# Powers of minus one half in the node stage: from VectorE's Newton steps to GpSimd

**Profile.** One profiled execution on the slowest core, in us unless ns is written; L12 is line 12 of the kernel. 1 busy time (PEld: TensorE's weight loads), 2 busy tenths in 40 slices (PEclk: granted clock), 3 DMA queues, 4 the chain that ended last, 5 costly groups with the idle time before them and its releaser, 6 DMA issues. The chain is left out here.

```text
span 2428.6 us, 47825 instructions
## 1 busy us (share of the span) xinstructions
PE 2261.5 (93%) x15564; PEld 1772.0 (73%) x15564; DVE 1992.2 (82%) x4785; ACT 1650.4 (68%) x3212; POOL 1453.5 (60%) x1427
## 2 busy tenths in 40 slices
PE   8979999999999999999999996689999999999973
PEld 4479999999999999999999985144455554555542
DVE  4869999999999989989999999998888863536664
ACT  2168888888888889898998886367777641112233
POOL 0056777777666566555555551367666754777773
PEclk9989999999999999999999998799999999999996
DMA  7366666666666666656656552345666626776652
GB/s 234 135 186 191 188 190 190 192 188 177 175 176 176 176 176 188 188 173 183 190 179 185 176 169 84 98 133 144 169 165 168 171 68 199 266 255 202 210 161 82
DMA packets 276204, 422.37 MB, mean 174 GB/s; under 512 B 127666, under 2 KB 198596, under 8 KB 273908
## 3 DMA queue, kind: packets, MB, share of 16 engines
q0 software_dynamic: 90368, 281.11, 39.2%
q1 hardware_dynamic: 170076, 116.99, 16.1%
q10 hardware_dynamic: 15512, 21.17, 2.5%
HBM read 354.78 MB, written 64.37 MB: 173 GB/s over the span
## 5 line engine op out<-in xcount | busy, mean ns | idle before, releaser
L870 POOL DMA_INDIRECT gathered<-p_table,src_t x784 | 817.4, 1043 | 579.4 <-issue 293.4
L870 POOL DMA_INDIRECT gathered<-hop_table,src_t x576 | 582.6, 1012 | 336.8 <-issue 156.4
L1039 PE MATMUL banks<-w_hi,hidden_hi 128*128 128x256 f32 x1568 | 461.6, 294 | 10.2 <-ACT banks L1420 9.8
L1039 PE MATMUL banks<-w_lo,hidden_hi 128*128 128x256 f32 x1568 | 442.3, 282 | 0.0
L1039 PE MATMUL banks<-w_hi,hidden_lo 128*128 128x256 f32 x1568 | 441.8, 282 | 0.0
L1535 ACT CAST counts<-banks 128x588 f32 (+4 forms) x460 | 309.5, 673 | 120.9 <-ACT counts L1535 54.6
L1903 DVE SCALAR_TENSOR_TENSOR hidden_lo<-banks,hidden_hi 128x512 fp32r<-128x512 f32 x392 | 268.5, 687 | 65.0 <-ACT hidden_hi L1406 62.4
L1039 PEld LDWEIGHTS banks<-w_hi,hidden_hi 128*128 128x128 f32 x1568 | 297.6, 190 | 19.2 <-ACT banks L1420 12.4
L1039 PEld LDWEIGHTS banks<-w_lo,hidden_hi 128*128 128x128 f32 x1568 | 298.5, 190 | 0.0
L1039 PEld LDWEIGHTS banks<-w_hi,hidden_lo 128*128 128x128 f32 x1568 | 297.8, 190 | 0.0
L1128 PE MATMUL banks<-parts,counts 128*128 128x512 f16 x980 | 292.4, 378 | 1.5 <-ACT counts L1535 1.4
(11 more groups left out here) (222 smaller groups left out, 5088.3 us busy)
## 6 DMA issues: line engine op xcount, KB each, us to landing
ea<-in_edge_attr SPq DMA_DIRECT2D x196, 128.0 KB, 3.3
counts_saved<-counts SPq DMA_DIRECT2D x16, 1568.0 KB, 9.6
ring<-counts_saved SPq DMA_DIRECT2D x16, 1568.0 KB, 8.7
gathered<-p_table,src_t POOLq DMA_INDIRECT x784
p_table<-p_t ACTq DMA_DIRECT2D x48, 256.0 KB, 2.0
gathered<-hop_table,src_t POOLq DMA_INDIRECT x576, 3.0
hop_table<-parts SPq DMA_DIRECT2D x10, 896.0 KB
x_saved<-x_room SPq DMA_DIRECT2D x7, 896.0 KB, 6.0
```

Of the source, the lines that this page charges most:

```text
L870: pool.indirect_dma_start(out=rows[:, n % slots, j, :], out_offset=None, in_=table[:, :], in_offset=bass.IndirectOffsetOnAxis(ap=src_t[:, ...
L1039: last = nc.tensor.matmul(banks[:, 4 + half, j % 2 * H:(j % 2 + 1) * H], lhs, rhs, start=False, stop=n == len(products) - 1, skip_group_ch ...
```

**Starting point.**

| what | before |
|---|---|
| median of 3 runs | 2427.97 us (2427.09 to 2428.72) |
| the profiled execution | 2430.64 us, span 2428.6 us |
| PE busy | 2261.5 us, 93% |
| DVE busy | 1992.2 us, 82%, 4785 instructions |
| ACT busy | 1650.4 us, 68% |
| POOL busy | 1453.5 us, 60%, 1427 instructions |
| mean granted TensorE clock | 0.972 |
| first gather of the edge stage starts | 128.06 us |
| last chunk's node pieces end | about 1525.8 us |

**Computes.**

```python
# edge network
ei = concatenate([x[src], edge_attr]); core = relu(ei @ W1 + b1) @ W2 + b2
gate = sigmoid(ei @ Wg + bg);          agg = segment_sum(gate * core, dst)
out = agg + x
out = (out - mean(out)) * rsqrt(var(out) + EPS) * gamma + beta
x = layernorm(x + out)                       # (v - mean) / sqrt(var + eps)
# convolution
deg = number of edges into the node + 1;     dinv = rsqrt(deg)
h = two hops of segment_sum(h[row] * dinv[row] * dinv[col], col)
x = layernorm(x + log_softmax(h @ W.T + b))
```

**Change tried.** VectorE's `newton` (a guess from the bits, three steps of three instructions) goes. Where it made 11 instructions for the first variance and the degree together, a copy of the degree's result, and 11 instructions for the second variance, GpSimd makes two `pow` instructions and later one, each of 128 x 7 elements against a tile of -0.5. A chunk has 45 pieces in place of 69. VectorE waits for `roots_made`; GpSimd waits for `node_work` and places its instructions in its list three groups behind the group whose slots hold the pieces that they read. The pieces of a chunk up to the second variance now spread over its groups but the last two, and the remaining ones fall into the last. GpSimd's gathers stand twice in its program, under a branch on the same flag (`fits`) as the other engines'.

```diff
--- before.py
+++ after.py
@@ -373,13 +373,12 @@
         w_2 = start_room[:, 2 * H2:3 * H2].rearrange("p (k n) -> p k n", k=KC)
         w_l_store = start_room[:, 3 * H2:3 * H2 + KC * H]
         hop_rows = start_room.bitcast(F16).rearrange("p (s j n) -> p s j n", s=HOP_SLOTS, j=TILES)
-        NODE_PIECES, OWN_ROWS = 6 * CHUNK + 27, 3
+        ROOTS_AT, NODE_PIECES, OWN_ROWS = (2 * CHUNK + 2, 6 * CHUNK + 3), 6 * CHUNK + 4, 3
         NODE_END = NODE_PIECES * NC + 2 * OWN_ROWS
         stats = at("stats", NODE_AT, [P, 2, CHUNK, 6])
         moments = at("moments", NODE_AT + 352, [P, 2, CHUNK, 2])
         squares = at("squares", NODE_AT + 480, [P, 2, CHUNK])
-        guess = at("guess", NODE_AT + 544, [P, 2, CHUNK])
-        term = at("term", NODE_AT + 608, [P, 2, CHUNK])
+        exponent = at("exponent", NODE_AT + 544, [P, CHUNK])
         deviation = at("deviation", 106880, [P, 2, 2, CHUNK])
         shift = at("shift", 106880 + 128, [P, 2, CHUNK])
 
@@ -393,7 +392,7 @@
         ea_turned ea_upper ea_ready hidden_product hidden_upper hidden_ready
         gate_product gate_seeded gate_ready core_seeded core_done msg_ready msg_upper msg_split0 msg_split1 hot_ready scattered agg_added
         slow_hot slow_scattered slow_added
-        node_work node_rows node_scaled counts_cleared w_l_stored final_loaded
+        node_work roots_made exponent_set node_rows node_scaled counts_cleared w_l_stored final_loaded
         slow_begun part_free
         codes_ready column_cleared built strip_ready evac_done column_added
         far_signed far_free far_ready far_spread far_hot far_gathered far_copied
@@ -529,6 +528,24 @@
         lower_at = [g + 2 for g in upper_at]
         stored_at = [g + 10 for g in upper_at]
         assert all(g % 2 == 0 for g in upper_at) and stored_at[-1] <= NG - 4 and begins[NC - 2] + CHUNK < NG
+
+        def piece_slots(c):
+
+            groups = begins[c + 1] - begins[c]
+            parts_of = ((0, groups - 2, 0, ROOTS_AT[1]), (groups - 1, groups, ROOTS_AT[1], NODE_PIECES))
+            ends = [0]
+            for start, end, piece, last in parts_of:
+                ends += [piece] * (6 * start + 1 - len(ends))
+                slots = 6 * (end - start)
+                ends += [piece + (last - piece) * (slot + 1) // slots for slot in range(slots)]
+            assert len(ends) == 6 * groups + 1 and ends[-1] == NODE_PIECES
+            return ends
+
+        node_slots = [piece_slots(c) for c in range(NC - 1)]
+
+        def roots_behind(c, n):
+
+            return begins[c] + (min(i for i, end in enumerate(node_slots[c]) if end >= ROOTS_AT[n]) - 1) // 6 + 3
 
         def rows_until(c):
 
@@ -883,10 +900,43 @@
             pool.wait_ge(S["w_l_stored"], 16)
             for n in range(P_SLOTS):
                 pool.wait_ge(S[f"p_stored{n}"], 16 * -(-(NB - n) // P_SLOTS))
-            for g in range(NG):
+            def gather_rows(g):
                 gather(p_table, gathered, 2, 0, "p_gathered", (("hidden_product", KC), ("gate_seeded", 2)), g)
                 if g in beta_at:
                     add_beta(beta_at.index(g))
+
+            def make_roots(c, n):
+
+                pool.wait_ge(S["node_work"], NODE_PIECES * c + ROOTS_AT[n])
+                if n == 0:
+                    wait_count(pool, S["node_rows"], CHUNK * (c - 1))
+                nc.gpsimd.tensor_tensor(deviation[:, c % 2, 0, :], squares[:, 0, :], exponent[:, :], ALU.pow).then_inc(
+                    S["roots_made"], 1)
+                if n == 0:
+                    nc.gpsimd.tensor_tensor(dinv[:, CHUNK * c:CHUNK * (c + 1)], squares[:, 1, :], exponent[:, :],
+                                            ALU.pow).then_inc(S["roots_made"], 1)
+
+            pool.wait_ge(S["fits_known"], 1)
+            nc.gpsimd.memset(exponent[:, :], -0.5).then_inc(S["exponent_set"], 1)
+            pool.wait_ge(S["exponent_set"], 1)
+            in_order = pool.value_load(fits[0:1, 0:1], min_val=0, max_val=1)
+            with pool.If(in_order):
+                for g in range(NG):
+                    gather_rows(g)
+                    for c in range(NC - 1):
+                        for n in range(2):
+                            if roots_behind(c, n) == g:
+                                make_roots(c, n)
+                for c in range(NC):
+                    for n in range(2):
+                        if c == NC - 1 or roots_behind(c, n) >= NG:
+                            make_roots(c, n)
+            with pool.Else():
+                for g in range(NG):
+                    gather_rows(g)
+                for c in range(NC):
+                    for n in range(2):
+                        make_roots(c, n)
 
             pool.wait_ge(S["hop_stored0"], 16 * all_copies)
             for g in range(DENSE, NG):
@@ -1981,27 +2031,6 @@
 
                 dve.wait_ge(S["node_work"], NODE_PIECES * c + q + 1)
 
-            def newton(c, q, first, table, of):
-
-                n = q - first
-                worked(c, q - 1)
-                if n == 0:
-                    return nc.vector.tensor_single_scalar(term[:, 0:of, :].bitcast(I32), table.bitcast(I32), 1,
-                                                          ALU.arith_shift_right)
-                if n == 1:
-                    return nc.vector.tensor_scalar(guess[:, 0:of, :].bitcast(I32), term[:, 0:of, :].bitcast(I32), -1.0,
-                                                   1597463007.0, ALU.mult, ALU.add)
-                if n % 3 == 2:
-                    return nc.vector.tensor_tensor(term[:, 0:of, :], guess[:, 0:of, :], guess[:, 0:of, :], ALU.mult)
-                if n % 3 == 0:
-                    return nc.vector.scalar_tensor_tensor(out=term[:, 0:of, :], in0=term[:, 0:of, :], scalar=-0.5, in1=table,
-                                                          op0=ALU.mult, op1=ALU.mult)
-                if n == 10 and of == 2:
-                    wait_count(dve, S["node_rows"], CHUNK * (c - 1))
-                to = deviation[:, c % 2, 0:of, :] if n == 10 else guess[:, 0:of, :]
-                return nc.vector.scalar_tensor_tensor(out=to, in0=term[:, 0:of, :], scalar=1.5, in1=guess[:, 0:of, :],
-                                                      op0=ALU.add, op1=ALU.mult)
-
             def node_piece(c, q):
 
                 L = CHUNK
@@ -2018,12 +2047,7 @@
                     return nc.vector.tensor_scalar(squares[:, 0, :], moments[:, 0, :, 1], EPS, None, ALU.add)
                 if q == 1:
                     return nc.vector.tensor_scalar(squares[:, 1, :], agg[:, tiles, H], 1.0, None, ALU.add)
-                if q < 13:
-                    return newton(c, q + 2 * L, 2 * L + 2, squares[:, :, :], 2)
-                if q == 13:
-                    worked(c, 2 * L + 12)
-                    return nc.vector.tensor_copy(dinv[:, tiles], deviation[:, c % 2, 1, :])
-                q -= 14
+                q -= 2
                 n, j = q // L, q % L
                 if n == 0:
                     rows = agg[:, L * c + j, 0:H]
@@ -2033,33 +2057,32 @@
                 if n == 1:
                     if j == 0:
                         dve.wait_ge(S["beta_added"], CHUNK * (c + 1))
-                    worked(c, 2 * L + 14 + j)
+                        dve.wait_ge(S["roots_made"], 3 * c + 2)
+                    worked(c, 2 * L + 2 + j)
                     return nc.vector.scalar_tensor_tensor(out=rows, in0=agg[:, L * c + j, 0:H],
                                                           scalar=deviation[:, c % 2, 0, j:j + 1], in1=rows, op0=ALU.mult, op1=ALU.add)
                 if n == 2:
-                    worked(c, 3 * L + 14 + j)
+                    worked(c, 3 * L + 2 + j)
                     return nc.vector.bn_stats(stats[:, 1, j, :], rows)
                 if n == 3:
-                    worked(c, 4 * L + 14 + j)
+                    worked(c, 4 * L + 2 + j)
                     return nc.vector.bn_aggr(moments[:, 1, j, :], stats[:, 1, j, :])
                 q -= 4 * L
                 if q == 0:
-                    worked(c, 6 * L + 13)
+                    worked(c, 6 * L + 1)
                     return nc.vector.tensor_scalar(squares[:, 0, :], moments[:, 1, :, 1], EPS, None, ALU.add)
-                if q < 12:
-                    return newton(c, q + 6 * L + 14, 6 * L + 15, squares[:, 0:1, :], 1)
-                if q == 12:
-                    worked(c, 6 * L + 25)
+                if q == 1:
+                    dve.wait_ge(S["roots_made"], 3 * c + 3)
                     return nc.vector.scalar_tensor_tensor(out=shift[:, c % 2, :], in0=moments[:, 1, :, 0],
                                                           scalar=-1.0, in1=deviation[:, c % 2, 0, :], op0=ALU.mult, op1=ALU.mult)
-                q -= 13
+                q -= 2
                 n, j = q // OWN_ROWS, q % OWN_ROWS
                 rows = x3[:, L * c + j, :]
                 if n == 0:
-                    worked(c, 6 * L + 26)
```

(6 more changed lines are left out.)

**Effect.** The kernel needs nearly the same time, 0.38% more.

The change makes the kernel slower: median 2437.49 us (2434.32 to 2441.07, 6 runs) against 2427.94 us (2426.56 to 2431.16, 6 runs), a ratio of 1.0038, 95% interval 1.0027 to 1.0049. The profiled execution has a span of 2435.9 us against 2428.6, so the two traces explain 7.3 us; the medians lie 9.5 us apart.

What follows compares the result with a forecast made beforehand. TensorE was taken to bound the edge stage, busy 634.68 of 650 us. Last chunk -3.6, start +1.3 and VectorE's relief -3 summed to -5.3 us, rounded to 2423 us, range 2415 to 2431 us.

Steps and rivals of the forecast that it cites:

- twelve short pauses should be absorbed: Edge stage: GpSimd, 362 us busy in 650, has slack and gathers run nearly two groups ahead, so its pauses cost nothing.
- late gathers at twelve waits: Edge stage: GpSimd's waits make each next gather about 1.5 us late; 18 us lost against 6 won, about 2440 us; slower 0.13.
- The chance of 0.13 for slower: Whole kernel: slower 0.13, against 0.47 for faster by over 0.2% and 0.40 for within 0.2%.
- The relief of VectorE inside the edge stage: Six chunks inside the edge stage: VectorE is spared some 29 us (144 times 0.2 us), of which 3 us are won.
- the cap by TensorE's idle time: Edge stage: TensorE idles only 15 us in 650, so only 3 us of VectorE's spared 29 us were taken back.
- The last chunk: VectorE's chain after the last edge group: first instruction set (2.4 us) hidden, second (2.2 us) replaced by one power; 3.6 us shorter.
- the wrong size of a power: GpSimd's power of 7 elements a partition: estimated at about 1 us with the hand-offs.
- The start: Before GpSimd's first gather at 128.06: a fill, a register load and a branch add 1.3 us.

**Why the prediction was wrong.**

The kernel took 2437.5 us where 2423 was forecast and 2427.9 was measured before. The main cause: GpSimd works its list in order. With its powers placed three groups behind the pieces that they read, it stood 2.7 to 5.1 us for VectorE and then spent 1.5 to 3.5 us in the powers. Eleven times the gap between two gathers was so 5.8 to 8.6 us long, of which about 5 us were free, and ScalarE waited 0.9 to 3.7 us for the rows of the gathers behind it; TensorE's product waits for the same rows. This cost 26.3 us of the edge stage (1385.7 us from the first gather to the last edge addition with GpSimd's waits and powers, 1359.5 without them), and more than ate up the 16.0 us by which VectorE's relief had shortened it (1375.5 before).

**The step that failed: "twelve short pauses should be absorbed".** The prediction judged by GpSimd's busy share (362 us in 650) and by gathers that run nearly two groups ahead. The share is an average; the question was the longest gap between two gathers. And of the two groups' lead, 6.8 us each by ScalarE's copies of gathered rows, only about 5 us could be lost without cost. Its rival, late gathers at twelve waits, was the right one: priced at 1.5 us each and 18 us in all, it measured 27.1 us of waiting for gathered rows, 25.1 of them at the eleven places. Its total of about 2440 us came near for a reason in part lucky, as it took too little for the late gathers and too little for the relief. The chance of 0.13 for slower was too low. The wait and the powers had to be added: with the powers alone (gaps of at most 3.7 us) the edge stage lost nothing, with the waits alone (gaps up to 5.3 us in nine of eleven places) it lost 1.8 us, no more than two traces can differ by, with both 26.3. With the powers one group later, where the pieces are done when GpSimd comes, the whole kernel took 2412.3 us, ratio to before 0.993.

The Trainium skill, "DMA: Bandwidth & Descriptors", section "Anatomy of one DMA — SWDGE (gpsimd) path", gives each DMA issued there a fixed cost of about 2.0 us beside the moving of its bytes. The trace agrees roughly: the last of four late gathers ended on GpSimd at 962.0 and ScalarE began with its rows at 964.66, 2.6 us later, the moving included.

**The relief of VectorE inside the edge stage** was put at 3 us, because TensorE idled only 15 us in 650. With GpSimd's part left out it was 16.0 us (19.0 with the remaining pieces spread evenly), more than half of what was spared: 138 instructions of about 0.2 us, some 28 us. (The prediction counted 24 instructions a chunk and 29 us; it is 23.) The failed step is the cap by TensorE's idle time. From 740 to 1480 us that time fell only from 10.2 to 5.7 us, so most of the gain came out of time in which TensorE is shown as busy. The count of matmuls showed that TensorE ran 3.3% slower where node work was mixed in, which is about 26 us in the 780 us with node work (estimate, from 7.96 and 7.69 matmuls a us). What stretches the matmuls inside their busy time no run here shows.

**The last chunk** was put at 3.6 us and measured 2.4. The forecast sum had the right path and the wrong size of a power: 1.5 to 1.65 us instead of about 1 us with its hand-offs. The first two, 3.2 us in a row, did not quite hide behind 2.85 us of gamma rows (0.64 us of wait left), and the last one cost 1.77 us (from the squares at 1529.99 to the shift at 1531.76) against 2.41 us before, so it won 0.6 and not 1.2. The Trainium skill, "GPSIMD Engine Reference", section "Engine selection", keeps elementwise adding, multiplying and maxima on VectorE, and puts those with two inputs at about twice the time on GpSimd. No run here compares like with like: one power of 1.48 us replaced eleven VectorE instructions that took 2.2 us.

**The start** was put at 1.3 us and measured 1.1 (the first gather at 129.16 us instead of 128.06).

With every term as measured, the forecast's sum would have read: -2.4 and +1.1, -16.0 for the relief, +26.3 for the late gathers, together +9.0 us; the two traces differ by 7.3 us and the medians by 9.5.

**What to carry to other kernels.**

Before you give work to an engine that also issues transfers in order, measure its longest tolerable gap, not its busy share: add the wait for the other engine and the work itself, at the exact place in its list, and compare with how early the transfer behind it is issued. Where the two together are too long, move the work to where its input is surely ready; one group later was worth 25 us here (2437.5 to 2412.3 us). And when the engine that paces a stage looks full, compare its count of instructions per us between stretches with and without the work in question, as its busy share can hide the gain.

**What the runs showed of the hardware that was not expected.**

GpSimd's power of 128 x 7 floats took 1.47 to 1.96 us, 1.63 on average in the kernel after, and 1.64 with a tile of ones in place of the variances; an addition of 128 x 256 took 0.94 to 1.01 us on average. A branch with its register load on GpSimd left 1.7 us of idle time between a fill and the first gather (1.71 or 1.72 in all six kernels that had it), twice the 0.84 us that VectorE's own left in the kernel before. Gathers on GpSimd, four for each group of edges, had about 5 us to spare: with the waits alone, gaps of up to 5.3 us between two of them cost 0.2 us at most; gaps of 5.8 to 8.6 us cost 0.8 to 3.7 us each, over both kernels.
